# A fused embedding, attention and expert kernel on one core: several small VectorE operations merged, and part of GpSimd's work in the mixing stage given to VectorE

**Profiler page.** How to read it: one execution, slowest core, us unless ns; L and a number is a source line. 1 busy time by engine, 2 the same in 40 slices (tenths; PEclk the granted TensorE clock), 3 DMA queues, 4 the chain that set the end, 5 groups by cost and what they waited for, 6 DMA issues and landing times. The chain is left out here.

```text
span 1942.9 us, 42283 instructions
## 1 busy us (share of the span) xinstructions
PE 1618.3 (83%) x12394; PEld 960.4 (49%) x12395; DVE 1510.0 (78%) x4269; ACT 1118.4 (58%) x1861; POOL 1089.0 (56%) x1260
## 2 busy tenths in 40 slices
PE   4788758998999999989678888888853899999997
PEld 2555532222222222222146666666643788888886
DVE  4999947999999999999737888878752666666664
ACT  1888855566666666666467767667621444444443
POOL 0000017677667667677213777767764677777776
PEclk9888869999999999999889999999966999999999
DMA  6566621232232232231020000000002222222221
GB/s 165 126 139 132 175 110 45 87 128 91 86 130 86 86 130 86 91 125 44 1 44 6 31 31 31 32 30 31 30 33 48 63 65 62 68 69 70 70 58 29
DMA packets 117628, 144.03 MB, mean 74 GB/s; under 512 B 16462, under 2 KB 103361, under 8 KB 113296
## 3 DMA queue, kind: packets, MB, share of 16 engines
q1 hardware_dynamic: 101136, 123.40, 22.3%
q0 software_dynamic: 16384, 19.37, 3.1%
HBM read 101.76 MB, written 45.09 MB: 76 GB/s over the span
## 5 line engine op out<-in xcount | busy, mean ns | idle before, releaser
L1794 POOL DMA_INDIRECT out_h<-y,x_rows x320 | 314.6, 983 | 139.6 <-issue 94.0
L1013 POOL TENSOR_TENSOR tree<-xs 128x1024 f32<-128x1024 f32 x64 | 151.4, 2365 | 255.7 <-POOLq L75 253.2
L1540 POOL DMA_INDIRECT pages<-rows,place_i x192 | 199.2, 1037 | 75.2 <-issue 74.0
L1739 ACT ACTIVATE act<-p_h 128x512 f32<-128x512 f32 x160 | 95.5, 597 | 248.8 <-PE p_h L1697 248.8
L870 ACT ACTIVATE w_wide<-p_w 128x1024 f32<-128x1024 f32 x128 | 131.2, 1025 | 180.2 <-PE p_w L755 179.1
L1771 DVE SCALAR_TENSOR_TENSOR hid<-p_h,x_rows,act 128x128 f32<-128x128 f32 x640 | 180.2, 344 | 37.1 <-ACT act L1739 30.6
L1721 PE MATMUL p_y<-w,hid_t 128*128 x1280 | 176.9, 279 | 21.4 <-issue 19.1
L1697 PE MATMUL p_h<-w,xt 128*128 x1280 | 169.3, 273 | 11.8 <-DVE hid L1771 8.8
L1721 PEld LDWEIGHTS p_y<-w,hid_t 128*128 128x128 f32 x1280 | 155.2, 190 | 39.8 <-issue 39.8
L744 PE MATMUL p_kv<-xs,wk 64*64 64x512 f32 x1024 | 141.8, 626 | 35.6 <-DVE qk L956 34.4
L941 DVE TENSOR_TENSOR w_wide<-p_kv,w_wide 128x1024 f32<-128x1024 f32 x128 | 152.9, 1215 | 18.8 <-PE p_kv L744 17.6
(11 more groups left out here) (289 smaller groups left out, 3929.7 us busy)
## 6 DMA issues: line engine op xcount, KB each, us to landing
xs<-in_x SPq DMA_DIRECT2D x32, 2048.0 KB, 7.7
pages<-pad SPq DMA_DIRECT2D x16, 1320.0 KB, 9.6
x_rows<-pages SPq DMA_DIRECT2D x160, 132.0 KB, 2.2
out_h<-y,x_rows POOLq DMA_INDIRECT x320, 2.2
ids<-in_ids SPq DMA_DIRECT2D x16, 256.0 KB, 5.6
pos<-in_pos SPq DMA_DIRECT2D x16, 256.0 KB, 3.5
pages<-rows,place_i POOLq DMA_INDIRECT x192, 2.4
raw<-in_w SPq DMA_DIRECT2D x4, 512.0 KB, 8.2
```

The lines of the kernel that those rows point to most:

```text
L1013: G.tensor_tensor(tree1[:, :].rearrange("p (y rowx) -> p y rowx", rowx=128), halves[:, rows, 0, :], halves[:, rows, 1, :], ALU.add).then_i ...
L1540: G.indirect_dma_start(out=n.pages, out_offset=bass.IndirectOffsetOnAxis(ap=place_i[:, (u - 8) % 4, r:r + 1], axis=0), in_=rows[:, (u - 8) ...
L1794: nc.gpsimd.indirect_dma_start(out=out_rows, out_offset=bass.IndirectOffsetOnAxis(ap=rows[:, uo, j, ROW_NO:ROW_NO + 1], axis=0), in_=y[:, ...
```

**Old kernel.**

| what | value |
|---|---|
| median of the timed runs | 1947.13 us |
| profiled execution, its own time | 1944.73 us |
| its span in the profile | 1942.9 us |
| text, 50 to 320 us: busy | PE 205.84, DVE 230.14, ACT 202.06, POOL 30.29 of 270 us; granted clock 0.82 |
| windows, 320 to 700 us: busy | PE 348.18, DVE 364.16, ACT 239.60, POOL 259.74 of 380 us; granted clock 1.00 |
| mixing, 1050 to 1200 us: busy | PE 131.58, DVE 127.17, ACT 108.27, POOL 102.15 of 150 us; granted clock 1.00 |
| experts, 1500 to 1943 us: busy | PE 399.82, DVE 267.17, ACT 184.06, POOL 314.58 of 443 us; granted clock 0.99 |

**Reference program.**

```python
def tok(features, ...):              # image: 4x4 windows, 8 heads
    reduce_feats = mean over each 4x4 window
    q  = ln(reduce_feats) @ Wq.T
    kv = ln(unf) @ Wkv.T                              # the 16 pixels of each window
    attn  = softmax(einsum('bhpd,bhpnd->bhpn', q * scale, k))
    aggre = einsum('bhpn,bhpnd->bhpd', attn, v)
    return reduce_feats + aggre @ proj_w.T + proj_b

def txt(byte_sequence, continuous_positions, ...):
    onehot = one_hot(byte_sequence, 64)               # three convolutions, gelu, gelu, sigmoid -> ctx
    amps   = emb[byte_sequence] * ctx
    lp     = locality_shapes[byte_sequence]
    center = byte_pos + lp[..., 0] * 0.05
    xd     = continuous_positions[:, None, :] - center[..., None]
    for s in range(4):
        width = abs(lp[..., 1]) * multiscale_widths[s] + 1e-5
        z     = xd / width[..., None]
        basis_total += exp(-0.5*z*z) * cos(phase + 2*pi*z) * sigmoid(lp[..., 2]) * scale_weights[s]**2
    return einsum('bsp,bsd->bpd', basis_total, amps)

h = concatenate([tok(x), txt(x_txt, positions)], axis=1)
xn = layernorm(h)
h = h + attn(xn)          # linear attention, 16 heads; attn ends in gelu(proj) + xn
h = h + ffn(layernorm(h)) # 16 experts, the best 2 of each token, weighted
return h
```

**Change tried.** In text, `z` is made by one subtract into a new tile `away` and one multiply over all four widths, both with broadcast operands, in place of 16 operations; the bytes are loaded by two DMAs, the lower half of the partitions shifted by one column, so that one comparison makes the one-hot matrix in place of two. In windows the difference for the variance is written back to PSUM, and the clamp reads it there with the constant 0 in place of a broadcast column; the product of scores waits for the clamp. In mixing VectorE does the residual add and the three operations from `over` to `fresh_pages`, and GpSimd issues its six DMAs in one row.

```diff
-        ids = sb("ids", [P, FOUR, TXT_T], I32)
+        IDS_W = TXT_T + 1
+        ids = sb("ids", [P, FOUR, IDS_W], I32)
+        away = sb("away", [P, FOUR, TXT_T])
...
-                    wait(sp, s["onehot_done"], 2 * i)
-                    sp.dma_start(ids[:, :, :].rearrange("p b t -> p (b t)"),
-                                 n.in_ids[0, bass.ds(i * 512, 512)].partition_broadcast(P)).then_inc(s["ids_in"], 16)
-                    wait(sp, s["z_done"], i - 1)
+                    wait(sp, s["onehot_done"], i)
+                    for half in range(2):
+                        sp.dma_start(ids[C * half:C * half + C, :, 1 - half:1 - half + TXT_T],
+                                     n.in_ids[0, bass.ds(i * 512, 512)].partition_broadcast(C).rearrange("p (b t) -> p b t", b=FOUR)).then_inc(s["ids_in"], 16)
+                    wait(sp, s["away_done"], i - 1)
...
-                        for b in range(FOUR):
-                            for k in range(SC):
-                                last = V.tensor_scalar(z[:, k, b, :], pos[:, v, b, :], center[:, v, b:b + 1], inv_w[:, v, b, k:k + 1],
-                                                       ALU.subtract, ALU.mult)
-                        last.then_inc(s["z_done"], 1)
+                        V.tensor_tensor(away[:, :, :], pos[:, v, :, :], center[:, v, :].unsqueeze(2).broadcast_to([P, FOUR, TXT_T]),
+                                        ALU.subtract).then_inc(s["away_done"], 1)
+                        dve.wait_ge(s["away_done"], i)
+                        V.tensor_tensor(z[:, :, :, :], away[:, :, :].unsqueeze(1).broadcast_to([P, SC, FOUR, TXT_T]),
+                                        inv_w[:, v, :, :].rearrange("p b k -> p k b").unsqueeze(3).broadcast_to([P, SC, FOUR, TXT_T]),
+                                        ALU.mult).then_inc(s["z_done"], 1)
...
-                        dve.wait_ge(s["ids_in"], 16 * (i + 2))
+                        dve.wait_ge(s["ids_in"], 32 * (i + 2))
                         wait(dve, s["emb_ready"], i + 1)
                         if isinstance(i, int) and i < 0:
+                            dve.wait_ge(s["ids_edged"], 2)
                             dve.wait_ge(s["zeroed"], 1)
-                        for half in range(2):
-                            V.tensor_scalar(onehot[C * half:C * half + C, :, 3 - half:3 - half + TXT_T], ids[C * half:C * half + C, :, :],
-                                            K("vocab")[C * half:C * half + C, :], None, ALU.is_equal).then_inc(s["onehot_done"], 1)
+                        V.tensor_scalar(onehot[:, :, 2:2 + IDS_W], ids[:, :, :], K("vocab"), None, ALU.is_equal).then_inc(s["onehot_done"], 1)
...
+                for half in range(2):
+                    G.memset(ids[C * half:C * half + C, :, TXT_T * half:TXT_T * half + 1], -1).then_inc(s["ids_edged"], 1)
+                pool.wait_ge(s["ids_edged"], 2)
...
-                        pe.wait_ge(s["var_done"], g + 1)
+                        pe.wait_ge(s["var_clamped"], g + 1)
...
-                        V.tensor_tensor(var[:, :], p_stat[:, :], mean_sq[:, :], ALU.subtract).then_inc(s["var_done"], 1)
+                        V.tensor_tensor(p_stat[:, :], p_stat[:, :], mean_sq[:, :], ALU.subtract).then_inc(s["var_done"], 1)
                         dve.wait_ge(s["var_done"], g + 2)
-                        V.tensor_tensor(var[:, :], var[:, :], K("none").broadcast_to([P, CHUNK]), ALU.max).then_inc(s["var_clamped"], 1)
+                        V.tensor_scalar(var[:, :], p_stat[:, :], 0.0, None, ALU.max).then_inc(s["var_clamped"], 1)
...
-                        wait(dve, s["f_fresh"], f)
                         V.tensor_scalar(over[0:DUOS, :], p_second[0:DUOS, 0:1], end[0:DUOS, (u - 6) % 4:(u - 6) % 4 + 1],
                                         limit[0:DUOS, (u - 6) % 4:(u - 6) % 4 + 1], ALU.add, ALU.subtract).then_inc(s["f_over"], 1)
+                        L = slice(0, DUOS)
+                        dve.wait_ge(s["f_over"], f + 1)
+                        V.tensor_scalar(asked[L, :], over[L, :], 0.0, 1.0 / P, ALU.max, ALU.mult).then_inc(s["f_asked"], 1)
+                        dve.wait_ge(s["f_asked"], f + 1)
+                        V.tensor_scalar(asked1[L, :], asked[L, :], ROUND_UP, MAGIC, ALU.add, ALU.add).then_inc(s["f_asked1"], 1)
+                        dve.wait_ge(s["f_asked1"], f + 1)
+                        wait(dve, s["f_page"], f)
+                        V.tensor_scalar(fresh[L, :], asked1[L, :], -MAGIC, None, ALU.add).then_inc(s["f_fresh"], 1)
...
+                    if on[0]:
+                        dve.wait_ge(s["a_xn"], a + 1)
+                        V.tensor_tensor(n.tokens[:, a, :], n.tokens[:, a, :], xn[:, u % 4, :], ALU.add).then_inc(s["a_added"], 1)
...
+                    if on[8]:
+                        dispatch(range(3, 6))
                     if on[6]:
                         now, new = slice((u - 6) % 4, (u - 6) % 4 + 1), slice((u - 5) % 4, (u - 5) % 4 + 1)
                         L = slice(0, DUOS)
-                        pool.wait_ge(s["f_over"], f + 1)
-                        pool.sem_inc(s["f_go"], 1)
-                        G.tensor_scalar(asked[L, :], over[L, :], 0.0, 1.0 / P, ALU.max, ALU.mult).then_inc(s["f_asked"], 1)
-                        pool.wait_ge(s["f_asked"], f + 1)
-                        pool.sem_inc(s["f_go"], 1)
-                        G.tensor_scalar(asked1[L, :], asked[L, :], ROUND_UP, MAGIC, ALU.add, ALU.add).then_inc(s["f_asked1"], 1)
-                        pool.wait_ge(s["f_asked1"], f + 1)
-                        wait(pool, s["f_page"], f)
-                        pool.sem_inc(s["f_go"], 1)
-                        G.tensor_scalar(fresh[L, :], asked1[L, :], -MAGIC, None, ALU.add).then_inc(s["f_fresh"], 1)
-                    if on[8]:
-                        dispatch(range(3, 6))
-                    if on[0]:
-                        pool.wait_ge(s["a_xn"], a + 1)
-                        G.tensor_tensor(n.tokens[:, a, :], n.tokens[:, a, :], xn[:, u % 4, :], ALU.add).then_inc(s["a_added"], 1)
-                    if on[6]:
                         pool.wait_ge(s["f_fresh"], f + 1)
                         G.tensor_tensor(used[L, new], used[L, now], fresh[L, :], ALU.add)
```

More of the change, by code:

```diff
@@ L85 @@
 F32_PARTS = [("ident", 128), ("center", 128), ("average", 128), ("mean32", 64), ("head32", 64),
-             ("center4", 64), ("mask4", 128), ("byte_pos", 1), ("none", 1), ("eps", 1), ("tiny", 1),
+             ("center4", 64), ("mask4", 128), ("byte_pos", 1), ("eps", 1), ("tiny", 1),
              ("pad_place", 1), ("earlier", 36), ("row_no", 6), ("vocab", 1), ("row_of_ones", 128)]
@@ L393, in text @@
         names = ("parts_hi parts_mid parts_done ids_in onehot_done c1_ready gelu1_done c2_ready gelu2_done ctx_ready emb_ready "
-                 "gates_done loc_done gates_eased factor_done amps_done width_made width_eased shift_made params_done z_done "
-                 "clamped squared bell_done rounded frac_done wave_done packet_done field_ready field_copied zeroed")
+                 "gates_done loc_done gates_eased factor_done amps_done width_made width_eased shift_made params_done away_done z_done "
+                 "clamped squared bell_done rounded frac_done wave_done packet_done field_ready field_copied zeroed ids_edged")
         s = {name: ctx.enter_context(nc.semaphore("t_" + name)) for name in names.split()}
@@ L466, in body @@
                     if pre:
-                        pe.wait_ge(s["onehot_done"], 2 * i + 4)
+                        pe.wait_ge(s["onehot_done"], i + 2)
                         wait(pe, s["gelu1_done"], i + 1)
```

**Forecast.** VectorE was taken to bound text, VectorE and TensorE windows, GpSimd mixing before the change and VectorE with TensorE after. Sum: 1947 - 22 - 35 - 36 = 1854 us, range 1815 to 1895 us.

**Effect.** The edit saved 5.5% of the run time.

The changed kernel takes 1838.16 us (1834.82 to 1839.44, 4 runs) against 1945.61 us before: 107.4 us less, a ratio of 0.9449 with a 95% interval of 0.9431 to 0.9467. The profiled execution took 1834.82 us, with a span of 1833.0 us.

A forecast was written before the change was run, and what follows sets the result against it.

The forecast's parts named there:

- 22 us from text: Text stage, sixteen steps: fewer VectorE operations for z and the merged one-hot halves save about 1.5 us a step, 22 us.
- 35 us from windows: Window stage, 32 pairs: the clamp reading PSUM no longer waits for GpSimd, 1.1 us a pair counted, 35 us.
- 36 us from mixing: Mixing stage, about 36 full steps: work moved from GpSimd to VectorE saves 1.0 us a step, 36 us.
- 0.69 + 2.3 us in place of 4.18: Text step: z as one 512-element subtract and one 2048-element multiply, in place of sixteen small instructions taking 4.18 us.
- 1.1 us a pair: Window stage: VectorE gives up 1.7 us a pair, but TensorE has only about that much slack, so 1.1 counted.
- The way to slower: Text z: if broadcast operands are slow, 11.9 us a step, not 4.18; kernel near 2000 us; slower had chance 0.05.
- VectorE and TensorE then bound the step near 12.7 us: Mixing step after the change: these two engines set it near 12.7 us, down from 13.7, saving 1.0 us.
- 0.5 us for `high`: Mixing step: of about 1.2 us that VectorE gains in work, about 0.5 comes back in the 6-element operation `high`.
- 2.5 us from GpSimd's round: Mixing step: GpSimd, going round without rest, loses some 2.5 us a step.

**Why the prediction was right, and which terms were off.**

**Main cause.** The kernel became 107.4 us faster because in three stages the engine that set the step lost work or a wait, and each part gives its gain alone: reading the window clamp's operand from PSUM 38.2 us, moving the residual add from GpSimd to VectorE 19.8 us, moving the finding of new pages 24.6 us, and merging VectorE's operations in text 26.3 us. They sum to 108.9 us.

**The direction and the size.** I forecast 1854 us (1815 to 1895) with 22 us from text, 35 us from windows and 36 us from mixing; it came to 1838.16 us. All three terms were too small, mixing the most.

**Text: right in mechanism.** I priced the new `z` by VectorE operations of the same size, 0.69 + 2.3 us in place of 4.18; the trace after has 0.684 + 2.293 us. The step fell from 14.23 to 12.74 us, the 1.5 us forecast. Sixteen steps of that are 24 us, not the 22 us I wrote down, and the text change by itself gave 26.3 us; where the other 2 us came from, and how much of the gain is `z` and how much the merged one-hot comparison, no run separates. By their durations `z` gave 1.20 us a step and the comparison 0.48.

**Windows: right, and the cause is shown.** I read the 2.375 us clamp, the larger of variance and 0, as a wait for GpSimd's tree add. Two runs show it: with the operand moved to PSUM and the broadcast kept, the clamp took 0.691 us and the kernel 1906.03 us; with both operands in SBUF and no column repeated, it took 2.36 us in the median and the kernel 1942.88 us against 1944.23. In the kernel before, the 30 clamps that overlap a tree add all end 0.55 us after it, and the two that overlap none take 0.69 us. The Trainium skill, "SBUF — State Buffer", section "SBUF: two separate sides", says that a VectorE instruction with two SBUF inputs contends with a GpSimd instruction that reads SBUF, and that the later of them waits for the other's whole instruction; the trace agrees, the clamp ending 0.55 us after the tree add ended. Of the 1.68 us that the clamp gave up I counted 1.1 us a pair, since TensorE had little slack. The pair fell by 1.31 us, from 20.62 to 19.31; over the whole stage VectorE now waits about 0.74 us a pair for queries and key products, where it waited about 0.32, and TensorE is busy 367.99 of 380 us in place of 348.18. I read this as TensorE having become the limit, a little later than I had counted; no run tests it.

**The way to slower did not come.** It was that a broadcast operand is slow in itself and would make `z` cost 11.9 us a step. The clamp with the broadcast kept at 0.691 us rules it out, and `z` took 2.98 us.

**Mixing: right that GpSimd set the step before, wrong in the size of what comes after.** The step that failed is "VectorE and TensorE then bound the step near 12.7 us", from which I took 1.0 us a step. GpSimd's round, from the first of its six DMAs to the first of the next step, is 12.00 us in place of 13.67, so that a steady step gave 1.67 us. Averaged over all 31 steps it is 1.25 us (13.62 to 12.37), with the start and the end of the pipeline and one stop of the changed kernel in which GpSimd waits 7.3 us for VectorE. VectorE does set the pace now, as far as the waits show: from 1000 to 1150 us it is busy 143.92 of 150 us and waits only 0.5 us for another engine, while GpSimd waits 1.6 us for VectorE's `page_shift`. But its own step is shorter than I had counted. I gave back 0.5 us for `high` (6 elements, held up behind GpSimd's residual add), and it gave 0.82, from 0.99 to 0.17. And I left out a second wait of VectorE, 0.36 us before `page_shift` in the step read here, which the change removed too. Taken off 12.7 us, these two leave 12.0, an estimate from those rows. GpSimd is close behind; which of the two would hold the step if the other were cut was not tried. That GpSimd was the limit before is shown by the residual add alone: moved to VectorE, it left VectorE's wait for the last result of GpSimd's round at 1.76 us, and yet the round fell to 12.90 us and the kernel to 1924.39 us. The two moves, run one by one, are worth 44.4 us together, where the forecast had 36.

**Where GpSimd's saving shrank.** I subtracted 2.5 us from GpSimd's round and it lost 1.67. The two pieces are 1.00 us for the add and 1.30 us for the new pages with their gap, 2.30 us. Part was lost again in the DMAs: the third of each round, which now starts while VectorE compares the pair numbers (`hot`), takes 1.65 us in place of 0.96.

**What to carry to other kernels.**

When a VectorE operation takes far longer than another of its size, look for a GpSimd operation that overlaps it and compare the two ends: a constant distance between them is a wait, and moving one operand to PSUM removes it without moving the work. An engine whose own round has no wait on another engine sets the step even at 70% busy (GpSimd before, 70.35 of 100 us in mixing), because gaps between dependent small operations and between DMA issues count in the round and not in the busy share. Moving work off it can cost part of the gain again, if its remaining instructions then start inside a VectorE operation with two SBUF operands: with the add alone moved, the fourth DMA took 1.22 us in place of 1.08, and with both moves the third took 1.65 in place of 0.96.

**What was not expected of the hardware.**

GpSimd's indirect DMAs also pay when they start inside a VectorE operation with two SBUF inputs. Times are us from the start of the span; 0.96 us is the median of such a DMA, before and after.

| VectorE operation, start to end | DMA starts | rest of the operation | DMA took |
|---|---|---|---|
| `hot`, 1155.52 to 1156.42 (both moves) | 1155.61 | 0.81 us | 1.65 us, 0.69 more |
| `hot`, 1208.08 to 1208.98 (new pages alone moved) | 1208.23 | 0.75 us | 1.58 us, 0.62 more |
| residual add, 1213.15 to 1213.70 (add alone moved) | 1213.42 | 0.28 us | 1.22 us, 0.26 more |

The extra time follows the rest of VectorE's operation to within about 0.13 us. The whole trace of the changed kernel agrees: 19 of these DMAs start with 0.63 to 0.82 us of `hot` still to run and take 0.50 to 0.69 us more, and the three that start with 0.13 us of it left or less take at most 0.01 us more. It is not the only thing that makes one longer, as the first DMA of a round takes 1.09 us with a reduction running beside it, and no run isolates it.
